# Expert tiles through a transposing DMA instead of load, TensorE transposes and copy, in a mixture-of-experts vision tower

## The chip, the cores and the metric

The kernel runs on one core of one Trainium2 chip. The metric is the device time of one execution in microseconds (us), as the median of several runs.

## What is computed

Two transformer-like layers over 16 images of 36 tokens (T = 576 tokens, D = 192 features). The first layer is a patch embedding, a state-space mixer and a mixture of 8 experts with one expert per token; the second is attention and a mixture of 8 experts with two per token plus one shared expert. The change is in the two mixtures:

```python
# first mixture: HID = 512, the best expert of each token
oe = silu(xe @ w1[e]) * (xe @ w2[e]) @ w3[e]
out = out.astype(jnp.bfloat16) * max_prob
# second mixture: I = 768, the best two of each token, and a shared expert
gate = jnp.minimum(xf @ W1, LIMIT); up = jnp.clip(xf @ W3, -LIMIT, LIMIT)
return jax.nn.silu(gate) * up @ W2
...
y = _expert(flat, w1s, w2s, w3s)
routed = jnp.einsum('etd,te->td', out_e, combine)
return (y + routed).reshape(B, T, D)
```

## The kernel before, in words

Each mixture is worked in tiles of 128 token rows that belong to one expert. Stage 1 (the first mixture, `L = 0` in the code) has 12 tiles of 2 chunks; a chunk is 256 of the hidden features (`CHUNK`). Stage 2 (`L = 1`) has 21 tiles of 3 chunks: tiles 0 to 4 (`lay.first` = 5) are the tokens in order for the shared expert, tiles 5 to 20 are routed ones. `Layer` (line 62) holds these counts.

A row in DRAM (`sorted0`, `sorted1`) has 512 bf16 columns (`ROW`), the float32 token split into high and low bf16 parts and padded, and behind them two float32 tags: where the result goes, and its weight. VectorE works out the slot of each token (`slots`, line 1404) and the expert of each tile (`tile_experts`, line 1425); POOL scatters the rows to their slots by indirect DMAs (`sort`, line 1064).

The order of the work is written out by hand for each engine, with counting semaphores between them. For tile n and chunk c, with q the running number of the chunk:

- ScalarE's queue loads the tile's rows into `xt` (`load_x`, line 902), two tiles ahead (`load_next`, line 913), behind VectorE's reading of the tags that lay in the same buffer. In stage 2 the first two routed tiles are loaded by POOL (line 1081), at the end of the sort.
- TensorE turns the rows by four transposes (`turn_x`, line 575; the instruction is line 584), during the tile before; ScalarE copies the result to `xT` (`turned_x`, line 908).
- TensorE multiplies gate and up (`gate_up`, line 597: five matmuls of 512 columns, shown at line 403), ScalarE takes Silu (line 944), VectorE clips (line 1350, stage 2 alone), multiplies (1355 or 1359) and splits into high and low (1362, 1364). TensorE turns the hidden features of chunk q-2 (`turn_h`, line 611; shown at 616), ScalarE copies them (921), and TensorE multiplies chunk q-3 with the down weights (`down`, line 620). Buffers alternate by twos.
- After the first chunk, VectorE moves the tags of tile n-1 to their place of use (`use_tags`, line 1335, lines 1340 and 1341) as soon as the scatter that used this place last is done, and reads those of tile n+1 (`read_tags`, line 1330). It scales a finished tile (`made`, line 1309), and POOL scatters it by token (`place`, line 1083, line 1086).

TensorE learns a tile's expert by a load of a register (`expert`, line 635; line 639), and the weights' addresses come from that register. In stage 1 all 12 loads stand ahead of the first tile. In stage 2 `sweep` (line 298) writes tiles 0 to 7 and 18 to 20 out and runs tiles 8 to 17 as a loop of five rounds with two tiles each; in the loop TensorE takes four experts out of one packed word (`four`, line 644), which `tile_experts` prepares with two operations of its own (lines 1436 and 1437). ScalarE and VectorE have such loops in both stages.

Beside this, SP loads the experts' weights (lines 336 to 353), and POOL splits them (`split`, line 1039). In stage 2 SP loads the last two experts when TensorE has turned two tiles (line 370), and POOL splits these two after the sort.

## Time and profile before

| | |
|---|---|
| median of 3 runs | 553.59 us (551.99 to 555.04) |
| the profiled execution | 552.25 us, of which 550.4 us are the span from the first to the last instruction |
| busy in the span | PE 404.3 (73%), PEld 272.2 (49%), DVE 405.5 (74%), ACT 206.4 (37%), POOL 255.3 (46%) us |
| granted TensorE clock | 0.882 of full speed in the mean |
| stage 1 and stage 2 | about 227 to 288 us and 388 to 550 us of the span |

PE is TensorE's matmuls, PEld its weight loads, DVE is VectorE, ACT is ScalarE, POOL is GpSimd; ACTq, SPq and POOLq are the queues on which these issue DMAs. Times are us from the start of the span, unless marked ns. L616 is line 616 of the kernel. A square bracket at the end of a row of the timeline is the idle time of the engine before it and what ended it. Matmuls overlap, so the distance between starts says more than their durations.

### The profile page before, as it was taken

Reading aid. Unit: us, or ns where it says so; the run is one execution under the profiler, and the core shown is the slowest. Engines: PE = TensorE matmul, PEld = TensorE weight load, DVE = VectorE, ACT = ScalarE, POOL = GpSimd, SP = SyncE. Lnnn points to the kernel's source line nnn. Section 1 sums busy time; section 2 is a strip of 40 time slices with the busy share of each in tenths; the row PEclk is TensorE's granted clock in tenths of the full one; section 3 lists DMA queues with packets and bytes.
Section 4 is the critical chain, followed back from the end, with each engine's and each line's share of the span. In section 5 each row is a group of like instructions: output and inputs, shape, how many; then the busy total and the mean of one; then the engine's idle time right before and its main releaser. Section 6 shows DMA issues by size and latency. Waiting matters only on the chain. (4 is left out here: it accounts for less than half of the span.)

```text
span 550.4 us, 8356 instructions
## 1 busy us (share of the span) xinstructions
PE 404.3 (73%) x2525; PEld 272.2 (49%) x2554; DVE 405.5 (74%) x860; ACT 206.4 (37%) x467; POOL 255.3 (46%) x183
## 2 busy tenths in 40 slices
PE   0756963857767764299955998788996699999880
PEld 0744741544446544156635663348753466666550
DVE  0368589799999976067858447787899988888782
ACT  1541346533653102045522522131452254455440
POOL 0069913555555691712238999761169411111120
PEclk9977786798999895599996799897898899999996
DMA  8985650000000016251115672641573121111003
GB/s 211 292 300 165 219 196 0 2 0 1 1 0 2 0 45 236 73 190 51 51 38 156 206 267 82 238 157 39 158 290 86 34 68 41 34 42 34 25 22 105
DMA packets 26945, 57.18 MB, mean 104 GB/s; under 512 B 4592, under 2 KB 15888, under 8 KB 26640
## 3 DMA queue, kind: packets, MB, share of 16 engines
q1 hardware_dynamic: 16208, 42.07, 22.9%
q10 hardware_dynamic: 8400, 9.89, 6.7%
q0 software_dynamic: 2304, 4.80, 2.7%
q8 instruction: 19, 0.31, 0.2%
q14 instruction: 14, 0.11, 0.1%
HBM read 50.10 MB, written 10.42 MB: 110 GB/s over the span
## 5 line engine op out<-in xcount | busy, mean ns | idle before, releaser
L403 PE MATMUL ps<-big 128*128 (+8 forms) x1381 | 262.7, 328 | 79.3 <-DVE big L1249 32.1
L403 PEld LDWEIGHTS ps<-big 128*128 128x128 bf16 (+4 forms) x1409 | 144.8, 114 | 153.7 <-issue 58.0
L1050 POOL TENSOR_TENSOR big<-big 128x1536 bf16<-128x1536 f32 (+3 forms) x34 | 72.3, 2128 | 45.3 <-DMA big<-in_ex 39.2
L1086 POOL DMA_INDIRECT by_token<-big,tag_to x28 | 28.0, 1001 | 130.1 <-DVE big L1323 88.8
L1105 POOL TENSOR_TENSOR big<-big 128x1152 f32<-128x1152 f32 x23 | 60.4, 2626 | 59.4 <-DVE big L1249 59.4
L944 ACT ACTIVATE big<-ps 128x256 f32<-128x256 f32 x87 | 33.4, 384 | 98.8 <-PE ps L403 78.2
L1249 DVE TENSOR_TENSOR_SCAN big<-big,ps 128x576 f32<-128x576 f32 x48 | 64.9, 1353 | 6.3 <-ACT big L878 0.6
L403 PE MATMUL ps<-big,ident 128*128 128x288 f32 x192 | 55.8, 438 | 1.0 <-DVE big L1282 1.0
L878 ACT ACTIVATE big<-big,negA 128x280 f32<-128x280 f32 x96 | 42.3, 517 | 30.5 <-DVE big L1249 30.5
L921 ACT ACTIVATE big<-ps 128x512 bf16<-128x512 bf16 x87 | 51.9, 597 | 4.4 <-PE ps L616 4.4
L1059 POOL TENSOR_TENSOR big<-land 64x768 bf16<-64x768 f32 (+1 forms) x34 | 44.7, 1316 | 2.8
L403 PEld LDWEIGHTS ps<-big,ident 128*128 128x128 f32 x192 | 36.9, 201 | 10.3 <-DVE big L1282 1.4
L1364 DVE TENSOR_TENSOR big<-big 128x256 bf16<-128x256 f32 x87 | 39.6, 455 | 3.0
L616 PE MATMUL ps<-identb,big 128*128 128x128 bf16 x348 | 33.6, 219 | 7.8 <-DVE big L1364 7.7
L1240 DVE TENSOR_TENSOR ps<-ps,big 128x576 f32<-128x576 f32 x48 | 35.6, 744 | 2.9 <-PE ps L403 2.8
L403 PE MATMUL ps<-xnT,big 96*128 96x288 f32 x96 | 33.5, 522 | 4.6 <-DVE big L1201 4.6
L616 PEld LDWEIGHTS ps<-identb,big 128*128 128x128 bf16 x348 | 25.0, 97 | 21.9 <-DVE big L1364 9.8
L1073 POOL DMA_INDIRECT sorted<-big,slot x18 | 17.2, 953 | 39.4 <-DVE slot L1420 34.6
L1362 DVE CAST big<-big 128x256 bf16<-128x256 f32 x87 | 31.6, 363 | 5.2 <-PE ps L616 1.0
L1355 DVE SCALAR_TENSOR_TENSOR big<-big 128x256 f32<-128x256 f32 x63 | 32.1, 510 | 2.2
L1350 DVE TENSOR_SCALAR big<-ps 128x256 f32<-128x256 f32 x63 | 26.6, 422 | 6.9 <-ACT big L944 6.4
L403 PEld LDWEIGHTS ps<-xnT,big 96*128 96x128 f32 x96 | 23.7, 252 | 13.8 <-DVE big L1201 5.9
(154 smaller groups left out, 432.7 us busy)
## 6 DMA issues: line engine op xcount, KB each, us to landing
big<-in_ex SPq DMA_DIRECT2D x9, 768.0 KB, 4.7
land<-in_ex SPq DMA_DIRECT2D x18, 384.0 KB, 3.1
big<-in_ex SPq DMA_DIRECT2D x9, 576.0 KB, 6.4
big<-in_ex SPq DMA_DIRECT2D x8, 512.0 KB, 4.5
land<-in_ex SPq DMA_DIRECT2D x16, 256.0 KB, 2.7
big<-sorted ACTq DMA_DIRECT2D x31, 129.0 KB, 2.1
big<-in_ex SPq DMA_DIRECT2D x8, 384.0 KB, 5.8
sorted<-in_blank SPq DMA_DIRECT2D x1, 2709.0 KB, 10.7
```

What stands on the lines that cost most here:

```text
L403: return nc.tensor.matmul(o_, l, r, start=start, stop=stop)
L616: last = nc.tensor.transpose(b[:, k, :], t.hb[:, r, k // 2, (k % 2) * P:(k % 2 + 1) * P], identb[:, :])
L878: last = nc.scalar.activation(dA[:, u % DECAY, j, :].rearrange("p (b t) -> p b t", b=HB)[:, :, 1:S], half(dtb[:, c, :], hf).rearrange("p ( ...
L921: nc.scalar.activation(t.hT[:, r].rearrange("p k m -> p (k m)"), ps[:, 2 + r, 0:CHUNK].bitcast(BF16), ACT.Copy).then_inc(sem(f"hT_done{L}" ...
L944: nc.scalar.activation(t.gs[:, r, :], ps[:, r, 0:CHUNK], ACT.Silu).then_inc(sem(f"silu_done{L}"), 1)
L1050: link(PV.tensor_tensor(wpair[L][:, e, lo:hi, 0], wf32[L][:, e, lo:hi], wpair[L][:, e, lo:hi, 1], ALU.subtract))
L1059: PV.tensor_tensor(wflat[L][64:128, e, at:at + lay.b], f[64:128], high[64:128], ALU.subtract).then_inc(sem("land_used"), 1)
L1105: PV.tensor_tensor(w, w, Cb[:, q * QUAD:(q + 1) * QUAD, :], ALU.mult).then_inc(sem("prod_done"), 1)
L1240: V.tensor_tensor(b, b, x2, ALU.mult).then_inc(sem("dbx_done"), 1)
L1249: V.tensor_tensor_scan(work[:, u % WORK, j:j + 2, :].rearrange("p s t -> p (s t)"), dA[:, u % DECAY, j:j + 2, :].rearrange("p s t -> p (s ...
L1355: V.scalar_tensor_tensor(t.hf[:, r, :], t.gs[:, r, :], SILU_LIMIT, t.up[:, r, :], ALU.min, ALU.mult).then_inc(sem(f"h_made{L}"), 1)
L1364: V.tensor_tensor(t.hb[:, r, 1, :], t.hf[:, r, :], t.hb[:, r, 0, :], ALU.subtract).then_inc(sem(f"h_split{L}"), 1)
```

## The change

- `load_x` issues a transposing DMA (`dma_start_transpose`) from the sorted rows straight to `xT`, and for routed tiles a second DMA for the 8 bytes of tags of each row. Tiles 0 and 1 are asked for ahead of the first tile, and tile n+1 (from tile 2 on) behind the first Silu of tile n. Before the first routed tile of stage 2 it waits for the sort. `xt`, `turn_x`, `turned_x` and `load_next` are gone, and POOL's two loads too.
- `gate_up` waits for the DMA, `read_tags` for the DMA of the tags.
- `sweep` writes out every tile in both stages. TensorE loads the experts' numbers in four groups of four, at the heads of tiles 3, 4, 5 and 6 of stage 2, those of tiles 5 to 8 first. `four` and the packed words are gone.
- SP's wait for two turned tiles becomes a wait for the first gate-and-up of stage 2.

```diff
@@ -70,9 +70,6 @@
         self.experts = E + shared
-        self.start = self.first + (3 if shared else 4)
         self.a, self.b, self.d = 2 * hid, hid, hid // P * D
@@ -220,7 +217,8 @@
                 self.row = self.rows[:, 0]
-                self.xt = carve(TAGGED).bitcast(BF16).rearrange("p (r c) -> p r c", r=2)
+                carve(-o % 8)
+                self.tag = carve(8).rearrange("p (r c) -> p r c", r=2)[:, :, 0:2]
                 self.xT = carve(2 * ROW // 2).bitcast(BF16).rearrange("p (r k m) -> p r k m", r=2, k=4)
@@ -232,7 +230,7 @@
-        tiles_cols = NT * TAGGED // 2 + TAGGED + ROW + 10 * CHUNK + 2 * D
+        tiles_cols = NT * TAGGED // 2 + 16 + ROW + 10 * CHUNK + 2 * D
         tl = (Tiles(Y0 - tiles_cols, 1), Tiles(Y0 + L1.cols, 2))
@@ -254,12 +252,11 @@
         slotf = sb("slotf", [TP, NT])
-        te_pairs = sb("te_pairs", [TP, 24])
         slot = sb("slot", [TP, 2, 2, NT], mybir.dt.uint32)
...
         tef = sb("tef", [TP, 24])
-        tei = sb("tei", [TP, 2, 2, 24], mybir.dt.int32)
+        tei = sb("tei", [TP, 2, 24], mybir.dt.int32)
         rounded = tl[0].up.bitcast(BF16)[:, :, 0:D]
@@ -295,18 +292,10 @@
-        def sweep(eng, L, step):
-            lay = LAYERS[L]
-            start = lay.start
-            for n in range(start):
-                step(n, n % 2)
-            rounds = (lay.tiles - start - 3) // 2
-            with eng.Fori(0, rounds) as i:
-                for t in range(2):
-                    step(2 * i + (start + t), (start + t) % 2)
-            for n in range(start + 2 * rounds, lay.tiles):
+        def sweep(L, step):
+            for n in range(LAYERS[L].tiles):
                 step(n, n % 2)
@@ -378,7 +367,7 @@
             load_experts(1, range(early, LATE))
-            sp.wait_ge(sem("tx_mm1"), 2)
+            sp.wait_ge(sem("gu_mm1"), 1)
             load_experts(1, range(LATE, L1.experts))
@@ -572,18 +561,6 @@
-                def turn_x(n, par):
-                    if L == 1 and isinstance(n, int) and n in (lay.first, lay.first + 1):
-                        pe.wait_ge(sem("ld_sorted"), 32)
-                    else:
-                        other = 16 if L == 1 and (not isinstance(n, int) or n > lay.first) else 0
-                        pe.wait_ge(sem(f"ld_xt{L}_{par}"), 8 * n + (16 - 8 * par - other))
-                    ge(pe, sem(f"xT_done{L}"), n)
-                    b = ps[:, 6, 0:ROW // 2].bitcast(BF16).rearrange("p (k m) -> p k m", k=4)
-                    for k in range(4):
-                        last = nc.tensor.transpose(b[:, k, :], t.xt[:, par, k * P:(k + 1) * P], identb[:, :])
-                    last.then_inc(sem(f"tx_mm{L}"), 1)
                 def w(kind, e, at, cols, part):
@@ -597,7 +574,7 @@
                     if c == 0:
-                        ge(pe, sem(f"xT_done{L}"), n + 1)
+                        pe.wait_ge(sem(f"ld_xt{L}_{par}"), 16 * (n // 2 + 1))
                     ge(pe, sem(f"silu_done{L}"), q - 1)
@@ -637,19 +614,9 @@
                             known[n] = 0 if n < lay.first else pe.value_load(
-                                tei[0:1, L, 0, n:n + 1], min_val=0, max_val=lay.experts - 1)
+                                tei[0:1, L, n:n + 1], min_val=0, max_val=lay.experts - 1)
                         return known[n]
                     return None
-                def four(n):
-                    word = pe.value_load(tei[0:1, L, 1, ds(n - 2, 1)], min_val=0, max_val=lay.experts ** 4 - 1)
-                    digits = []
-                    for _ in range(3):
-                        digits.append(pe.snap(word % lay.experts))
-                        word = pe.snap(word // lay.experts)
-                    return digits + [word]
-                in_loop = []
@@ -659,36 +626,27 @@
                     rank(1)
-                turn_x(0, 0)
                 def step(n, par):
-                    if isinstance(n, int) and n == lay.first and L == 1:
-                        pe.wait_ge(sem(f"te_ready{L}"), 1)
-                    if isinstance(n, int):
-                        recent = [expert(n - b) if n >= b else 0 for b in range(3)]
-                    else:
-                        if par == lay.start % 2:
-                            in_loop[:] = four(n)
-                        at = 2 + (par - lay.start) % 2
-                        recent = [in_loop[at], in_loop[at - 1], in_loop[at - 2]]
+                    if L == 1 and n >= lay.first - 2:
+                        if n == lay.first - 2:
+                            pe.wait_ge(sem("te_ready1"), 1)
+                        at = lay.first + 4 * (n - lay.first + 2)
+                        for m in range(at, min(at + 4, lay.tiles)):
+                            expert(m)
+                    recent = [expert(n - b) if n >= b else 0 for b in range(3)]
                     e = recent[0]
...
                         gate_up(n, par, c, e)
-                        if c == 0 and not (isinstance(n, int) and n == lay.tiles - 1):
-                            turn_x(n + 1, 1 - par)
                         if not isinstance(n, int) or q >= 2:
...
-                if L == 0:
-                    for n in range(lay.tiles):
-                        step(n, n % 2)
-                else:
-                    sweep(pe, L, step)
+                sweep(L, step)
                 Q = CH * lay.tiles
@@ -893,7 +851,6 @@
                 CH = lay.chunks
-                x_rows = xs_d[L].rearrange("(n p) c -> n p c", p=P)
                 o_rows = made_d.rearrange("(n p) c -> n p c", p=P)
@@ -901,20 +858,14 @@
-                    if isinstance(n, int) and (n >= lay.tiles or L == 1 and n in (lay.first, lay.first + 1)):
-                        return
-                    act.dma_start(t.xt[:, par, :].bitcast(F32), tile(x_rows, n)).then_inc(sem(f"ld_xt{L}_{par}"), 16)
-                def turned_x(n, par):
-                    act.wait_ge(sem(f"tx_mm{L}"), n + 1)
-                    nc.scalar.activation(t.xT[:, par].rearrange("p k m -> p (k m)"),
-                                         ps[:, 6, 0:ROW // 2].bitcast(BF16), ACT.Copy).then_inc(sem(f"xT_done{L}"), 1)
-                def load_next(n, par):
-                    if not (isinstance(n, int) and n < lay.first):
-                        act.wait_ge(sem(f"tag_read{L}"), n - (lay.first - 1))
-                    load_x(n + 2, par)
+                    if lay.first and n == lay.first:
+                        act.wait_ge(sem("sorted1"), 16 * lay.top * NT)
+                    act.dma_start_transpose(t.xT[:, par], xs_d[L].bitcast(BF16)[n * P:(n + 1) * P, 0:ROW]).then_inc(
+                        sem(f"ld_xt{L}_{par}"), 16)
+                    if n >= lay.first:
+                        ge(act, sem(f"tag_read{L}"), n - lay.first - 1)
+                        act.dma_start(t.tag[:, par, :], xs_d[L][n * P:(n + 1) * P, ROW // 2:TAGGED // 2]).then_inc(
+                            sem(f"ld_tag{L}_{par}"), 16)
@@ -927,14 +878,10 @@
                     act.wait_ge(sem("in_order"), 16)
-                    load_x(0, 0)
-                    load_x(1, 1)
                 if L == 0:
                     act.wait_ge(sem("sorted0"), 16 * NT)
-                    load_x(0, 0)
-                    load_x(1, 1)
-                turned_x(0, 0)
-                load_next(0, 0)
+                load_x(0, 0)
+                load_x(1, 1)
@@ -942,16 +889,14 @@
                         nc.scalar.activation(t.gs[:, r, :], ps[:, r, 0:CHUNK], ACT.Silu).then_inc(sem(f"silu_done{L}"), 1)
-                        if c == 0 and not (isinstance(n, int) and n == lay.tiles - 1):
-                            turned_x(n + 1, 1 - par)
+                        if c == 0 and 1 <= n < lay.tiles - 1:
+                            load_x(n + 1, 1 - par)
                         if not isinstance(n, int) or q >= 2:
                             turned_h(q - 2, r)
-                        if c == 1 and not (isinstance(n, int) and n == lay.tiles - 1):
-                            load_next(n + 1, 1 - par)
                         if c == CH - 1 and isinstance(n, int) and 2 <= n < lay.first + 2 and lay.first:
...
-                sweep(act, L, step)
+                sweep(L, step)
                 for q in range(CH * lay.tiles - 2, CH * lay.tiles):
@@ -1074,11 +1019,6 @@
                 pool.wait_ge(sem(f"sorted{L}"), 16 * lay.top * NT)
-                if L == 0:
-                    return
-                for n in range(lay.first, lay.first + 2):
-                    ge(pool, sem(f"tx_mm{L}"), n - 1)
-                    pool.dma_start(t.xt[:, n % 2, :].bitcast(F32), xs_d[L][n * P:(n + 1) * P]).then_inc(sem("ld_sorted"), 16)
@@ -1329,8 +1269,8 @@
-                    dve.wait_ge(sem(f"tx_mm{L}"), n + 1)
-                    V.tensor_copy(tags[:, par, :], t.xt[:, par, ROW:TAGGED].bitcast(F32)).then_inc(sem(f"tag_read{L}"), 1)
+                    dve.wait_ge(sem(f"ld_tag{L}_{par}"), 16 * ((n - lay.first) // 2 + 1))
+                    V.tensor_copy(tags[:, par, :], t.tag[:, par, :]).then_inc(sem(f"tag_read{L}"), 1)
@@ -1377,7 +1317,7 @@
                     read_tags(0, 0)
-                sweep(dve, L, step)
+                sweep(L, step)
                 use_tags(lay.tiles - 1, (lay.tiles - 1) % 2)
@@ -1431,11 +1371,7 @@
                 link(V.tensor_scalar(tef[:, 0:J], tef[:, 0:J], float(lay.experts - E - 1), None, ALU.add))
-                link(V.tensor_copy(tei[:, L, 0, lay.first:lay.tiles], tef[:, 0:J]))
-                link(V.scalar_tensor_tensor(te_pairs[:, 0:J - 1], tef[:, 1:J], float(lay.experts), tef[:, 0:J - 1], ALU.mult, ALU.add))
-                V.scalar_tensor_tensor(tei[:, L, 1, lay.first:lay.tiles - 3], te_pairs[:, 2:J - 1], float(lay.experts ** 2),
-                                       te_pairs[:, 0:J - 3], ALU.mult, ALU.add).then_inc(sem(f"te_ready{L}"), 1)
+                V.tensor_copy(tei[:, L, lay.first:lay.tiles], tef[:, 0:J]).then_inc(sem(f"te_ready{L}"), 1)
```

## Rows read from the trace of the kernel before

**Rows 1.** Windows, stage 2: us; PE, PEld, DVE, ACT, POOL busy (count); PEclk, DMA share, GB/s

```profile
447.00:513.00 66.00, 61.74 (x513) 40.87 (x520) 56.06 (x172) 33.34 (x76) 10.68 (x11) 1.00 0.16 45
```

**Rows 2.** Timeline of TensorE, one routed tile's end: start us, us, engine line op

```profile
460.33 0.39 PE L616 MATMUL ps<-identb,big 128*128 128x128 bf16 x4
...
462.18 0.39 PE L616 MATMUL ps<-identb,big 128*128 128x128 bf16 x4
...
465.01 0.39 PE L584 MATMUL ps<-identb,big 128*128 128x128 bf16 x4
...
465.23 0.39 PE L616 MATMUL ps<-identb,big 128*128 128x128 bf16 x4
```

**Rows 3.** Line 639, 512 to 514 us: count, duration ns, first and last start

```profile
L639 PEldq TENSOR_LOAD <-tei x3: 302/303/303, 512.1 to 513.4; - x3
```

**Rows 4.** Timeline behind the loop: TensorE and ScalarE

```profile
514.60 1.28 PE L403 MATMUL ps<-big 128*128 x4 [1.66 <-issue]
...
515.92 0.38 ACT L944 ACTIVATE big<-ps 128x256 f32<-128x256 f32 x1 [2.81 <-PE ps L403]
```

**Rows 5.** Timeline, stage 2: first Silu of tiles 7 and 20

```profile
446.27 0.38 ACT L944 ACTIVATE big<-ps 128x256 f32<-128x256 f32 x1 [1.14 <-PE ps L403]
...
528.38 0.38 ACT L944 ACTIVATE big<-ps 128x256 f32<-128x256 f32 x1 [1.73 <-PE ps L403]
```

**Rows 6.** Timeline, stage 1: first Silu of tiles 2, 3 and 11

```profile
240.61 0.38 ACT L944 ACTIVATE big<-ps 128x256 f32<-128x256 f32 x1 [1.22 <-PE ps L403]
...
245.88 0.38 ACT L944 ACTIVATE big<-ps 128x256 f32<-128x256 f32 x1 [0.97 <-PE ps L403]
...
277.81 0.38 ACT L944 ACTIVATE big<-ps 128x256 f32<-128x256 f32 x1 [1.02 <-issue]
```

**Rows 7.** Timeline, stage 1: POOL's scatters and VectorE's tag move

```profile
277.70 0.96 POOL L1086 DMA_INDIRECT by_token<-big,tag_to  x1 [2.77 <-DVE big L1327]
...
280.12 0.15 DVE L1340 COPY tag_w<-tags 128x1 f32<-128x1 f32 x1 [0.45 <-DMA by_token<-big,tag_to]
...
281.36 0.96 POOL L1086 DMA_INDIRECT by_token<-big,tag_to  x1 [2.70 <-DVE big L1327]
```

**Rows 8.** Page, parts 3 and 6: DMA queue (packets, MB, share); issues (KB, us to landing)

```profile
q10 hardware_dynamic: 8400, 9.89, 6.7%
...
big<-sorted ACTq DMA_DIRECT2D x31, 129.0 KB, 2.1
```

**Rows 9.** DMA issues of 234-236, 238-240, 394-398 and 398-401 us, in this order

```profile
big<-sorted ACTq DMA_DIRECT2D x1, 129.0 KB, 6.0
...
big<-sorted ACTq DMA_DIRECT2D x1, 129.0 KB, 3.0
...
big<-sorted ACTq DMA_DIRECT2D x1, 129.0 KB, 9.1
...
big<-sorted ACTq DMA_DIRECT2D x1, 129.0 KB, 6.6
```

**Rows 10.** Groups by line and form: count, busy us, mean ns, idle before

```profile
L1323 DVE TENSOR_SCALAR big<-ps,tag_w 128x192 f32<-128x192 f32 x16 | 6.6, 413 | 2.5 <-issue 2.5
...
L1340 DVE COPY tag_w<-tags 128x1 f32<-128x1 f32 x28 | 4.2, 149 | 5.8 <-DMA by_token<-big,tag_to 5.8
```

**Rows 11.** Timeline, stage 2: first Silu of tile 1

```profile
398.37 0.38 ACT L944 ACTIVATE big<-ps 128x256 f32<-128x256 f32 x1 [0.56 <-PE ps L403]
```

**Rows 12.** Timeline of VectorE, first chunks of tiles 2 and 3, and beside POOL

```profile
406.46 0.41 DVE L1350 TENSOR_SCALAR big<-ps 128x256 f32<-128x256 f32 x1
...
411.46 0.41 DVE L1350 TENSOR_SCALAR big<-ps 128x256 f32<-128x256 f32 x1
...
413.92 2.69 DVE L1355 SCALAR_TENSOR_TENSOR big<-big 128x256 f32<-128x256 f32 x1
```

**Rows 13.** Timeline of VectorE, two chunks of a routed tile

```profile
461.18 0.43 DVE L1350 TENSOR_SCALAR big<-ps 128x256 f32<-128x256 f32 x1
...
462.80 0.42 DVE L1350 TENSOR_SCALAR big<-ps 128x256 f32<-128x256 f32 x1
```

## The prediction

> **What bounds the kernel now.** I read the windows first, then the timeline of the two expert stages, then their DMAs. Through most of stage 2 TensorE is busy nearly without a gap (61.74 of 66 us, granted clock 1.00), and VectorE comes close behind with 56.06 us [rows 1]. A tile there has three chunks. A chunk takes TensorE 1.85 us (460.33 to 462.18), and the four transposes of the next tile's x add 0.22 us, the distance from their start to the next instruction (465.01 to 465.23) [rows 2]. So a tile costs TensorE 5.77 us. But from 462.18 to 465.23 there are 3.05 us where 2.07 belong: 0.98 us at the head of the loop. Behind the loop three register loads run from 512.1 to 513.4 [rows 3], and TensorE stands still for 1.66 us [rows 4]. From the first Silu of tile 7 to that of tile 20 it is 82.11 us, 6.32 a tile [rows 5], although 5.77 would do.
>
> Stage 1 has two chunks a tile, 2 x 1.85 + 0.22 = 3.92 us; tiles 3 to 11 take 31.93 us, 3.99 each [rows 6]. Another loop is nearly as long there: POOL scatters one tile 3.66 us after the other (277.70, 281.36), and VectorE already waits 0.45 us for the scatter at 280.12 before it may move the tags [rows 7]. It would bound a tile at about 3.7 us.
>
> **The x rows.** Removed per tile: a plain load issued nearly two tiles ahead, 0.22 us of TensorE and one ScalarE copy. The copy is worth nothing by itself, since ScalarE waits for matmuls in both stages. Added: a transposing DMA of the same bytes straight to xT, issued after the first Silu of the tile before. That is what matters most. The transfer must land and five matmuls must run before the next tile's first Silu, which follows their start by 1.32 us (514.60 to 515.92) [rows 4]. So a tile can't be shorter than X + 1.35 us, X being the time from issue to landing. Before, this wait was spread over nearly two tiles and X did not matter.
>
> X is in no row. From below: a plain load of the same bytes takes 2.1 us [rows 8]; with a little more for the issue I take 2.2. From above: the queue of these loads moved 8400 packets in 6.7% of 16 engines' 550.4 us, 70 ns each [rows 8]. The destination has four blocks of 128 columns, so each of the 128 rows falls into four pieces of 256 bytes: 32 pieces an engine instead of 8. At the full 70 ns that is 1.7 us more, X = 3.8. If transposing costs more than a packet's price, X has no upper bound here; plain loads took up to 9.1 us beside other traffic [rows 9]. I take 3.2: small pieces should cost less than the mean packet, but hardly a quarter of it.
>
> Stage 1 with X = 3.2: the period is the larger of 3.7 and 4.55, against 3.99. The start loses too. Its transposes and copies are gone, but the load of tile 2 is now issued at about 235 to 236, when the last expert's weights fill the DMAs. Plain loads of such stretches took 6.0 and then 3.0 us, and were in by about 242 [rows 9]; the load of tile 2 was out before that traffic until now. Tile 2's Silu would be near 242 + 1.35 = 243.3 instead of 240.61, tile 3's at 247.8 instead of 245.88 [rows 6]: +1.9 us. Eight more tiles at 4.55 - 3.99 add 4.5. Stage 1: +6.4 us.
>
> The Trainium skill (VectorE: DVE Perf Modes, The three transpose paths) gives 390 ns for a 128x128 bf16 transpose on TensorE and 1309 ns through the DMA; four blocks one after another would be an estimate of 5.2 us, which points to the slow rival below, while its TensorE figure is far above the 0.22 us that four blocks take here.
>
> **The tags.** 28 small DMAs (12 and 16 routed tiles) follow the x rows on ScalarE's queue, beside its idle time. VectorE reads tags in the step in which they are requested, with a store and its next chunk queued behind. They land at least one issue after the x rows, VectorE gets there some 2 us after the Silu, so it will wait over 1 us. Then come the copy, the scaling of 0.41 us [rows 10] and the next multiplication, and only the matmuls of the next tile's second chunk wait for these. That allows a tile of about X + 1.1, less than the X + 1.35 of the x rows, so I cost the wait at nothing. Its cover is the x wait: if tags land much later than x, VectorE sets the period instead.
>
> **Stage 2, tiles 0 to 6.** The start is VectorE's: it finishes the slots before its first chunk, so an earlier first matmul buys nothing. The two pair operations dropped from the tile table give 0.4 us. The load of tile 2 moves behind the first Silu of tile 1, 398.37 [rows 11], where two experts' weights are in flight. Plain loads issued in 394 to 398 and 398 to 401 took 9.1 and 6.6 us [rows 9], so it lands at 406 to 407 and VectorE starts the tile near 407.9 instead of 406.46 [rows 12]: +1.5. The register loads now come in four bursts of four, before tiles 3, 4, 5 and 6. Three cost 1.66 us of idle TensorE at 0.65 us apart; four cost 2.3. Tile 3 thus reaches VectorE at 415.6 instead of 411.46. Then POOL splits the last two experts, and one VectorE operation takes 2.69 us [rows 12]; time lost in that stretch counts for a third, and it ends about a microsecond earlier, as POOL no longer issues two x loads. I put +1.0 behind it; the burst of tile 4 lies under VectorE. The burst of tile 5 shows by 0.9, since VectorE has a chunk in hand, that of tile 6 by 2.8, as TensorE's 5.55 + 2.3 stand against a VectorE tile of 5.0 before (406.46 to 411.46). With 0.3 for tile 7: +5.0 us.
>
> **Stage 2, tiles 7 to 20.** No loop heads and no late register loads. TensorE alone would need 5.55 a tile. VectorE needs 3 x 1.62 (461.18 to 462.80) [rows 13], plus a scaling of 0.41 and three tag operations of about 0.15 [rows 10]: 5.7. So the transposes' 0.22 us are worth next to nothing here; VectorE is late next. I take 5.75: 13 x 5.75 = 74.8 instead of 82.1, -7.3 us, and +0.3 in the drain for VectorE's lag. X + 1.35 = 4.55 doesn't bind. The unrolled code of ScalarE and VectorE costs and gives nothing; both queues had spare time. Stage 2: 5.0 - 7.3 + 0.3 = -2.0 us.
>
> **Sum.** +6.4 - 2.0 = +4.4 us on the profiled execution, 552.25 to 556.6. That one was 1.3 us under the median of 553.59, within the spread of the three; so I forecast 558.0 for the median.
>
> **Rivals.** All are spread by about 3 us by how much of the four bursts shows. (1) The transposing DMA is about as fast as the plain one, X = 2.2 to 2.8. With X = 2.3 stage 1 is bound by the scatter loop: +0.8 at tile 3, 8 x (3.73 - 3.99) = -2.1, with stage 2 -3.3 us, so 550.3; were most bursts covered too, 547.5. With X = 2.8 it is +0.5, 554. For it: equal bytes. Against it: four times the pieces. It decides below X = 2.6, where X + 1.35 falls under today's 3.99. The Trainium skill (Advanced Engine Details and Errata, X-Bar Transpose (TRN2)) says that transpose DMAs are as fast as regular ones; by that rule this rival would be the result, and no row here has such a DMA. (2) The forecast, X from 2.8 to 3.8: 554 to 564. (3) The transposition costs microseconds of its own, X above 3.8. X = 4: stage 1 +14, in all +12, 565.6. X = 5: stage 1 +23, and from X = 4.4 on the x rows bound stage 2 too (6.35 against 5.75 for 13 tiles, +8), near +30, 583. For it: packets of 70 ns are already dear. Against it: only 128 KB.
>
> **Chances.** The first 0.30 (faster 0.18, same 0.10, slower 0.02), the second 0.42 (0.02, 0.15, 0.25), the third 0.28, all slower. Same is within 0.5%, 2.8 us, about what a measurement can tell from no change. Together 0.20, 0.25 and 0.55. The range goes from the fast case with part of the bursts covered, 549, to the middle of the slow case, 578; about 0.05 lies below and 0.13 above.
>
> **What would show it.** Right: TensorE in stage 1 idles before each tile's first matmul, released by the DMA, for about 0.8 us; landings of some 3.2 us; even distances of 5.7 to 5.8 us after tile 7; gaps of 1 to 2.3 us before tiles 3, 5 and 6; a late tile 2 in both stages. Wrong: landings near 2.2 or above 4; TensorE waiting for VectorE that waits for tags; bursts of loads without a gap.

## The result, and the profile after

The kernel after takes 576.56 us in the median of 4 runs (574.47 to 577.24), against 553.3 for the kernel before: a ratio of 1.040, 95% interval [1.036, 1.044]. The forecast was 558.0. The sign held; the size, +23 us instead of +4.4, did not. The profiled execution has a span of 575.4 us, 25.0 over that of before. The medians in this document are over all runs of a kernel, and the ratios leave out the runs in a slower state that executions fall into whatever the kernel: two of ten of the plain rows, one of six of "two ahead, behind the copy", and two of four of "behind the copy", whose other two took 573.52 and 566.12 us.

I read the timeline of ScalarE first: the first Silus of tiles 3 and 11 of stage 1, then of tiles 1, 7 and 20 of stage 2.

```profile
251.82 0.38 ACT L891 ACTIVATE big<-ps 128x256 f32<-128x256 f32 x1 [0.98 <-PE ps L392]
...
291.80 0.38 ACT L891 ACTIVATE big<-ps 128x256 f32<-128x256 f32 x1 [1.55 <-PE ps L392]
...
411.49 0.38 ACT L891 ACTIVATE big<-ps 128x256 f32<-128x256 f32 x1 [0.70 <-PE ps L392]
...
467.38 0.38 ACT L891 ACTIVATE big<-ps 128x256 f32<-128x256 f32 x1 [0.97 <-PE ps L392]
...
553.21 0.38 ACT L891 ACTIVATE big<-ps 128x256 f32<-128x256 f32 x1 [0.97 <-PE ps L392]
```

Set beside [rows 5, 6, 11] they divide the 25 us:

| stretch | before | after | difference | forecast |
|---|---|---|---|---|
| up to tile 3 of stage 1 | 245.88 | 251.82 | +5.9 | +1.9 |
| tile 3 to tile 11 | 31.93 | 39.98 | +8.1 | +4.5 |
| to tile 1 of stage 2 | 120.56 | 119.69 | -0.9 | 0 |
| tile 1 to tile 7 | 47.90 | 55.89 | +8.0 | +5.0 |
| tile 7 to tile 20 | 82.11 | 85.83 | +3.7 | -7.3 |
| behind it | 22.0 | 22.2 | +0.2 | +0.3 |

Every stretch of expert tiles is worse than forecast, the first three of them by 3 to 4 us each and the last by 11. TensorE, busy for 61.74 of 66 us before [rows 1], now has gaps there (windows, columns as in that group):

```profile
447.00:513.00 66.00, 55.38 (x411) 33.52 (x412) 48.54 (x148) 23.94 (x55) 6.92 (x8) 0.94 0.21 41
```

Was it the landing? The DMA issues give the median of all transposing ones, then of one in steady stage 1 (issued at 271.2) and the one for tile 2 (issued at 236.9); last field, us from issue to landing:

```profile
big<-sorted ACTq DMA_TRANSPOSE x33, 2.8
...
big<-sorted ACTq DMA_TRANSPOSE x1, 3.3
...
big<-sorted ACTq DMA_TRANSPOSE x1, 7.1
```

Most of the steady ones were 3.1 to 3.3 in stage 1 (one was 4.4) and 2.6 to 2.8 in stage 2, where 3.2 was forecast. The landing was right in size. What I had not looked at is in the timeline of one stage 1 tile:

```profile
271.24 0.38 ACT L891 ACTIVATE big<-ps 128x256 f32<-128x256 f32 x1 [1.60 <-PE ps L392]
271.24 1.21 ACTq L863 DMA_TRANSPOSE big<-sorted  x1
271.26 1.79 PE L392 MATMUL ps<-big 128*128 x11
...
272.49 0.59 ACTq L867 DMA_DIRECT2D big<-sorted  x1
...
273.13 0.60 ACT L872 ACTIVATE big<-ps 128x512 bf16<-128x512 bf16 x1 [1.51 <-issue]
...
273.86 0.72 PE L392 MATMUL ps<-big 128*128 x6 [0.59 <-ACT big L872]
...
274.74 1.28 PE L392 MATMUL ps<-big 128*128 x5 [0.16 <-DMA big<-sorted]
```

ACTq is ScalarE's sequencer, and in all these timelines its instructions go one after the other. It spends 1.21 us issuing the transposing DMA and 0.59 on the tag DMA. From the Silu to the end of both are 1.84 us, and the copy of the turned h (L872) stands behind them, 1.51 us late. TensorE's down projection waits 0.59 us for that copy; for the x rows it then waits only 0.16. The page has the sum: the copy is idle for 39.0 us "<-issue", and by the view of its line TensorE waits for it 29 times, 22.0 us in all. For the rows TensorE waits 20.5 us in 6 waits, but 14.4 of them ahead of the first tile, where the kernel before waited 13.8 too. The second row, VectorE waiting for the tags, is as large; 12.0 us of it are one wait ahead of the first tile, and a kernel below takes the rest away without any gain in the steady tiles (columns: busy us, mean ns, idle before it and what ended it):

```profile
L872 ACT ACTIVATE big<-ps 128x512 bf16<-128x512 bf16 x87 | 51.9, 597 | 50.6 <-issue 39.0
...
L1273 DVE COPY tags<-big 128x2 f32<-128x2 f32 x28 | 4.7, 169 | 36.7 <-DMA big<-sorted 36.7
```

By line, the issues took (ns, minimum, median and maximum):

```profile
L863 ACTq DMA_TRANSPOSE big<-sorted x33: 1205/1207/2820, 228.2 to 546.8; - x33
...
L867 ACTq DMA_DIRECT2D big<-sorted x28: 590/592/1553, 229.5 to 548.1; - x28
```

and in the kernel before:

```profile
L906 ACTq DMA_DIRECT2D big<-sorted x31: 334/344/451, 227.1 to 511.3; - x31
```

The maximum is at tile 2 of stage 1, where the weights fill the DMAs (0.87 busy from 236 to 240 us). The issue itself takes 2.82 us there, the copy waits 3.12, TensorE 2.72 for the copy and then 2.42 for the rows:

```profile
236.92 2.82 ACTq L863 DMA_TRANSPOSE big<-sorted  x1
...
239.78 0.59 ACTq L867 DMA_DIRECT2D big<-sorted  x1
240.42 0.60 ACT L872 ACTIVATE big<-ps 128x512 bf16<-128x512 bf16 x1 [3.12 <-issue]
...
241.16 0.68 PE L392 MATMUL ps<-big 128*128 x6 [2.72 <-ACT big L872]
...
244.26 1.03 PE L392 MATMUL ps<-big 128*128 x2 [2.42 <-DMA big<-sorted]
```

These matmuls then run slowly. TensorE had been busy for 0.68 of the 4 us before 244, and the window behind it shows a granted clock of 0.50, the lower of its two levels (1.2 GHz):

```profile
244.00:247.00 3.00, 2.74 (x11) 1.33 (x12) 1.22 (x4) 0.38 (x1) 0.00 (x0) 0.50 0.00 0
```

So the Silu of tile 2 comes 2.35 us behind the first of them (244.26 to 246.61), not 1.32 [rows 4].

The queue's packets, against 8400 in 6.7% [rows 8]:

```profile
q10 hardware_dynamic: 25920, 10.15, 8.7%
```

17,520 more, for 33 transposing DMAs and the tags.

### The profile page after: what moved, and what is told of

Read it like the earlier page. It is cut to its first block and busy times, and to the rows that moved or that the text cites. A ratio compares the mean times of both kernels' runs of the same rounds, so it can differ in the third digit from the quotient of the medians.

```text
span 575.4 us, 7867 instructions
## 1 busy us (share of the span) xinstructions
PE 408.8 (71%) x2421; PEld 263.6 (46%) x2421; DVE 403.8 (70%) x856; ACT 190.5 (33%) x434; POOL 254.5 (44%) x181
## 3 DMA queue, kind: packets, MB, share of 16 engines
q10 hardware_dynamic: 25920, 10.15, 8.7%
## 5 line engine op out<-in xcount | busy, mean ns | idle before, releaser
L392 PE MATMUL ps<-big 128*128 (+8 forms) x1409 | 272.2, 335 | 116.0 <-DVE big L1189 31.7
L872 ACT ACTIVATE big<-ps 128x512 bf16<-128x512 bf16 x87 | 51.9, 597 | 50.6 <-issue 39.0
L392 PE MATMUL ps<-big,ident 128*128 128x288 f32 x192 | 57.6, 450 | 1.0 <-DVE big L1222 1.0
L392 PEld LDWEIGHTS ps<-big,ident 128*128 128x128 f32 x192 | 38.6, 210 | 11.0 <-DVE big L1222 1.4
L1304 DVE TENSOR_TENSOR big<-big 128x256 bf16<-128x256 f32 x87 | 41.4, 476 | 3.0
L593 PEld LDWEIGHTS ps<-identb,big 128*128 128x128 bf16 x348 | 26.7, 100 | 28.0 <-DVE big L1304 8.7
L1302 DVE CAST big<-big 128x256 bf16<-128x256 f32 x87 | 32.8, 377 | 3.0
L1273 DVE COPY tags<-big 128x2 f32<-128x2 f32 x28 | 4.7, 169 | 36.7 <-DMA big<-sorted 36.7
## 6 DMA issues: line engine op xcount, KB each, us to landing
sorted<-in_blank SPq DMA_DIRECT2D x1, 2709.0 KB, 10.5
big<-in_xtok ACTq DMA_DIRECT2D x1, 1728.0 KB, 11.8
```

The lines of the kernel that those rows point to most:

```text
L392: return nc.tensor.matmul(o_, l, r, start=start, stop=stop)
L593: last = nc.tensor.transpose(b[:, k, :], t.hb[:, r, k // 2, (k % 2) * P:(k % 2 + 1) * P], identb[:, :])
L872: nc.scalar.activation(t.hT[:, r].rearrange("p k m -> p (k m)"), ps[:, 2 + r, 0:CHUNK].bitcast(BF16), ACT.Copy).then_inc(sem(f"hT_done{L}" ...
L1302: V.tensor_copy(t.hb[:, r, 0, :], t.hf[:, r, :]).then_inc(sem(f"h_high{L}"), 1)
L1304: V.tensor_tensor(t.hb[:, r, 1, :], t.hf[:, r, :], t.hb[:, r, 0, :], ALU.subtract).then_inc(sem(f"h_split{L}"), 1)
```

## The experiments

Three theories. **Q**: ScalarE's in-order queue is held by the two issues, and the copy of the turned h comes late through it. **L** (X in the first expectations): the landing of the transposing DMA (or its traffic) sets the tile, as the prediction had it. **B**: the bursts of register loads cost more than the unrolling gives. The distances are between first Silus, in the profiled execution, of which there is one for each kernel. Each ratio is to runs of the kernel before made beside that kernel's, whose medians were 553.2 to 555.9 us. Stage 1 is the same in SyncE issues and tags at once as in after, and comes out 1.1 us shorter in both, so differences of a microsecond between two rows say little.

| kernel | median us | ratio to before, 95% | stage 1, tiles 3 to 11 | stage 2, 1 to 7 | 7 to 20 |
|---|---|---|---|---|---|
| before | 553.3 | | 31.9 | 47.9 | 82.1 |
| after | 576.56 | 1.040 [1.036, 1.044] | 40.0 | 55.9 | 85.8 |
| plain rows | 552.49 | 0.995 [0.990, 0.999] | 32.4 | 52.9 | 76.3 |
| behind the copy | 574.49 | (no interval) | 39.4 | 54.8 | 83.7 |
| unrolled alone | 549.83 | 0.989 [0.980, 0.998] | 31.4 | 52.8 | 75.1 |
| the same, single loads | 549.08 | 0.990 [0.985, 0.995] | 31.9 | 47.8 | 77.9 |
| after, single loads | 575.35 | 1.036 [1.029, 1.043] | 39.5 | 51.3 | 86.7 |
| SyncE issues | 563.25 | 1.014 [1.009, 1.020] | 38.9 | 55.8 | 74.0 |
| two tiles ahead | 568.15 | 1.022 [1.018, 1.027] | 37.3 | 55.1 | 83.7 |
| hold alone | 569.75 | 1.029 [1.023, 1.034] | 39.5 | 54.8 | 85.1 |
| tags at once | 565.11 | 1.017 [1.012, 1.022] | 38.9 | 54.5 | 76.5 |
| two ahead, behind the copy | 541.89 | 0.976 [0.970, 0.982] | 32.2 | 46.8 | 75.1 |
| the same, SyncE issues | 540.89 | 0.977 [0.972, 0.982] | 30.6 | 47.0 | 75.2 |
| the same, plain | 541.04 | 0.975 [0.970, 0.979] | 30.4 | 46.7 | 75.1 |

**Plain rows.** After, with a plain DMA of the same bytes; the rows reach the matmuls unturned.

```diff
-act.dma_start_transpose(t.xT[:, par], xs_d[L].bitcast(BF16)[n * P:(n + 1) * P, 0:ROW])
+act.dma_start(t.xT[:, par].rearrange("p k m -> p (k m)").bitcast(F32), xs_d[L][n * P:(n + 1) * P, 0:ROW // 2])
```

> The changed kernel with a plain DMA of the same bytes in the place of each transposing one, into the same buffer, with the same waits; the rows are not turned, so the experts are fed other numbers. Theory Q (ScalarE's queue is held by the issues, 1.21 us for the transposing DMA and 0.59 for the tags, so the copy behind them is late and TensorE waits for it): the hold falls to about 0.34 + 0.59 us, stage 1 to about 4.0 us a tile from 4.86, stage 2 to about 5.8 from 6.45, in all near 556. Theory X (the landing of 3.2 us bounds the tile): landing 2.1, stage 1 about 3.9, stage 2 unchanged at 6.45, in all near 563. Theory B (the unrolling with its bursts of register loads lost the time): nothing changes, near 574.

24 us go with the transposing alone; the order, the tags' DMAs and the bursts stay. So the price is the transposing DMA's, but both its landing (2.1 us here) and its issue (0.33) have changed. The distances came as Q had them, 4.05 and 5.87 us a tile; by L stage 2 would have stayed at 6.45. The queue's packets, against 25,920 with the transposing:

```profile
q10 hardware_dynamic: 12720, 10.15, 7.5%
```

**Behind the copy.** After, with the load of the next tile moved behind the first copy of the turned h.

```diff
-    load_x(n + 1, 1 - par)      # ahead of turned_h(q - 2, r)
+    load_x(n + 1, 1 - par)      # behind it
```

> The changed kernel with ScalarE issuing the next tile's DMAs behind its copy of the hidden features instead of ahead of it. Q: the copy is on time, TensorE's 0.6 us wait for it in each tile goes; the next chunk's Silu is then up to 1 us late instead, so stage 2 gains about 0.3 us a tile, 4 to 8 us less in all, 569 to 573. X: the rows land 0.6 us later, stage 1 goes from 4.86 to 5.4 and stage 2 is unchanged: 583. B: no change, 576.

Nearly nothing in stage 1. The copy is in time now (263.14, no wait), yet TensorE stands still before the next tile's first matmul at 266.67, 3.6 us behind the issue at 263.09. The profile puts the wait down to "issue", but nothing else is missing there than the rows.

```profile
262.87 0.38 ACT L891 ACTIVATE big<-ps 128x256 f32<-128x256 f32 x1 [1.92 <-PE ps L392]
...
263.09 1.21 ACTq L863 DMA_TRANSPOSE big<-sorted  x1
263.14 0.59 ACT L872 ACTIVATE big<-ps 128x512 bf16<-128x512 bf16 x1
264.34 0.59 ACTq L867 DMA_DIRECT2D big<-sorted  x1
...
266.67 1.28 PE L392 MATMUL ps<-big 128*128 x5 [1.25 <-issue]
```

In stage 1 the landing is a second bound, close behind the hold. In stage 2 it is the landing of the tags:

```profile
484.75 0.17 DVE L1273 COPY tags<-big 128x2 f32<-128x2 f32 x1 [1.61 <-DMA big<-sorted]
...
485.50 1.28 PE L392 MATMUL ps<-big 128*128 x5 [1.53 <-DVE big L1290]
```

VectorE waits for the tags, and TensorE for VectorE. Four tiles between 7 and 14 take 7.1 to 8.0 us so, with waits for tags of 1.6 to 2.7, where most others take 5.7 to 6.1. By its time this run decides nothing between Q and L: L had said 583 us with 5.4 a tile in stage 1 (it is 4.9), and Q 569 to 573.

**Two tiles ahead.** After, with three xT buffers and the load issued two tiles ahead, still before the copy.

```diff
-    if c == 0 and 1 <= n < lay.tiles - 1:
-        load_x(n + 1, 1 - par)
+    if c == 0 and n < lay.tiles - 2:
+        load_x(n + 2, par)      # xT[:, n % 3], three buffers
```

> The changed kernel with three buffers for turned rows and each tile's DMA issued two tiles ahead, as the plain load was; ScalarE still issues all. X alone: stage 1 falls from 4.85 to 3.8 us a tile, 12 us less and some 4 more for tile 2 of either stage, about 560. Q: the hold of 1.86 us, the copy of 0.6, the down matmuls of 0.7 and gate-and-up with 1.32 still make a ring of about 4.6 us in stage 1, and stage 2 stays at 6.4 to 6.6; only tile 2's waits go, about 568 to 570.

The mirror image: a landing has nearly two tiles' time and no steady tile waits for it any more, nor does VectorE for tags (one wait of 12.1 us is left of the 36.7); tile 2 of stage 1 comes after 5.0 us instead of 9.7. But the steady tiles still take 4.8 us, in stage 2 6.4, with the same late copy. Only the last distance of stage 1, tile 10 to 11, is 3.70, and there no load is left to issue:

```profile
269.13 1.21 ACTq L863 DMA_TRANSPOSE big<-sorted  x1
...
270.38 0.59 ACTq L867 DMA_DIRECT2D big<-sorted  x1
...
271.01 0.60 ACT L872 ACTIVATE big<-ps 128x512 bf16<-128x512 bf16 x1 [1.51 <-issue]
...
271.75 0.72 PE L392 MATMUL ps<-big 128*128 x6 [0.59 <-ACT big L872]
```

**Hold alone.** Plain rows, with two more tag-sized DMAs on ScalarE's queue per routed tile: the hold without transposing (the rows unturned, as before).

```diff
+for k in range(2):
+    act.dma_start(spare[:, 2 * (21 * L + n) + k, :], xs_d[L][n * P:(n + 1) * P, ROW // 2:TAGGED // 2])
```

> The kernel of plain rows (no row is turned, the experts are fed other numbers) with two more tag-sized DMAs a routed tile on ScalarE's queue, whose data nobody reads: the queue is held for 0.34 + 3 x 0.6 us, about 2.1, but the rows land in 2.1 us. Q: stage 1 at 4.8 or more, stage 2's routed tiles at 6.5 or more, in all about 576. X: like the plain rows, 552 to 554.

```profile
263.97 0.33 ACTq L864 DMA_DIRECT2D big<-sorted  x1
...
264.33 0.46 ACTq L868 DMA_DIRECT2D big<-sorted  x1
...
264.82 0.94 ACTq L871 DMA_DIRECT2D spare<-sorted  x2
...
265.80 0.60 ACT L876 ACTIVATE big<-ps 128x512 bf16<-128x512 bf16 x1 [1.46 <-issue]
...
266.54 0.68 PE L393 MATMUL ps<-big 128*128 x6 [0.55 <-ACT big L876]
```

The landing of the rows is 2.1 us, no row is transposed, and all three distances come out within 1.1 us of those of after. So the hold suffices for the loss in the steady tiles. It brings back 17 of the 24 us in the medians, where I had expected nearly all (about 576). The profiled execution is 12.0 us shorter than that of after: 4.7 are in tile 2 of stage 1 (5.0 us here against 9.7), 3.5 in the attention stretch (below) and 2.3 in the three distances.

**SyncE issues.** After, with the transposing DMAs of tiles 6 to 20 of stage 2 issued by SyncE, and the tags still by ScalarE.

```diff
+for n in range(6, L1.tiles):
+    sp.wait_ge(sem("gu_mm1"), L1.chunks * (n - 1) + 1)
+    sp.dma_start_transpose(tl[1].xT[:, n % 2], xs_d[1].bitcast(BF16)[n * P:(n + 1) * P, 0:ROW])
```

> The changed kernel with SP issuing the transposing DMAs of tiles 6 to 20 of stage 2 at the same moment (after the first gate-and-up of the tile before); the tags stay with ScalarE, so its queue is held for 0.6 us a tile instead of 1.86. Stage 1 is as it was. Q: stage 2 runs at 5.7 to 5.8 us a tile behind tile 7 instead of 6.4 to 6.6, 9 to 10 us less in all, about 566. X (the landing time, unchanged here): no change, 576.

Same DMAs, same moment, another queue: tiles 7 to 20 fall from 85.8 to 74.0 us, and stage 1, untouched, stays. The landings stay too, at 2.5 to 2.7 us in most tiles. In stage 2 this separates Q from L and from traffic. The Trainium skill (DMA: Bandwidth & Descriptors, Issuing engines are not separate DMA queues) says that issuing from several engines saves only the sequencer's time, "usually small relative to the DMA itself". Here that time, 1.21 us beside a landing of 2.6 to 2.8, was worth 11.8 us over 13 tiles, so in this kernel it was not small.

**Tags at once.** After, with stage 2's tags in one DMA; in that stage only 1.21 us of the hold remain.

```diff
-act.dma_start(t.tag[:, par, :], xs_d[L][n * P:(n + 1) * P, ROW // 2:TAGGED // 2])   # per tile
+act.dma_start(t.tag, xs_d[1][n * P:].rearrange("(n p) c -> p n c", p=P)[:, :, ROW // 2:TAGGED // 2])   # once
```

> The changed kernel with the tags of all routed tiles of stage 2 in one DMA at the first of them; stage 1 is as it was. The hold falls from 1.86 to 1.24 us a tile, and VectorE's waits for tags go. Q: the copy is late by 0.6 us less, stage 2 at 5.8 to 5.9 us a tile, 8 us less in all, 568. If the transposing issue alone decides: under 2 us less.

The 16 small DMAs of 1 KB were worth 9.3 us: 5.8 us in most tiles instead of 6.4. The first 1.2 us of the hold are nearly covered: the copy still comes 0.88 us late, but from tile 7 on TensorE waits for it 0.9 us in all, against 9.3 us in after. The tag DMA's 0.6 are what TensorE waits for. VectorE's waits for tags went here too, but two tiles ahead they had gone without the tiles getting shorter.

**Unrolled alone,** with and without bursts, and **after with single loads**. Before, with the loops unrolled (nothing else of the change), first with the bursts, then with each expert's number loaded when its tile comes:

```diff
-with eng.Fori(0, rounds) as i:
-    for t in range(2):
-        step(2 * i + (start + t), (start + t) % 2)
+for n in range(lay.tiles):
+    step(n, n % 2)
```

> The kernel before with its loops written out and with the four bursts of four register loads, the rows as before (load, TensorE transposes, copy). By my prediction's terms: the loop heads and late loads give 7.2 us back, the bursts cost 3.7 to 5, so about 550 (549 to 552). If the bursts are what cost the changed kernel its time (B): over 560.

> The kernel before with its loops unrolled, each expert's number loaded singly when its tile comes (no bursts), and nothing else of the change. The kernel before with the unrolling and the bursts gave 549.8 us, ratio 0.989. If the bursts cost what their rows show (three bursts of four loads ahead of tiles 5 to 7 of stage 2, about 2 us each beside what a single load costs), this gives 545 to 549 us and stage 2 stays at 5.8 us a tile. If the loads are hidden either way, the ratio is 0.989 again, within 0.003.

> The changed kernel with each register load at the head of its own tile in place of four bursts of four. By my terms the bursts before tiles 3, 5 and 6 go: 3 to 5 us less, 572. B: over 15 us less. If TensorE's wait for the rows covers the loads anyway: no change, 576.

The bursts do show, as "issue" waits of TensorE in the unrolled kernel:

```profile
418.87 1.28 PE L396 MATMUL ps<-big 128*128 128x512 bf16 x5 [1.92 <-issue]
...
443.05 1.28 PE L396 MATMUL ps<-big 128*128 x5 [1.62 <-issue]
```

They cost 4.9 us between tiles 1 and 7 (52.8 against 47.9), and the unrolling gives 7.0 between 7 and 20 (75.1 against 82.1): both close to the forecast. Single loads give back 5.0, but then each of the later tiles takes 5.99 instead of 5.78, 2.8 us in all. In the kernel after they give 4.6 and take 0.9 (I had expected 572 us, and 575.35 came), and the ratio does not tell the two apart. B is out as the cause. For the unrolled kernel with single loads I had expected 545 to 549 us, or the ratio of 0.989 again if the loads were hidden either way. The ratio is 0.990, but the distances show that the loads are hidden neither way, only paid elsewhere. In its profiled execution the attention stretch is 3.6 us shorter (below).

**The two bounds together.** If hold and landing (of the rows in stage 1, of the tags in stage 2) bound a tile at nearly the same length, each cure by itself moves little and both together move much. So: single loads, each stage's tags by one DMA, three buffers, two tiles ahead, and behind the copy; then the same with SyncE issuing tiles 6 to 20 of stage 2, one tile ahead; then that with plain DMAs.

```diff
-    load_x(n + 1, 1 - par)      # ahead of turned_h(q - 2, r)
+    load_x(n + 2, par)          # behind turned_h(q - 2, r), three buffers
-    act.dma_start(t.tag[:, par, :], xs_d[L][n * P:(n + 1) * P, ROW // 2:TAGGED // 2])   # per tile
+    act.dma_start(t.tag[:, 0:lay.routed, :], rows[:, :, ROW // 2:TAGGED // 2])          # once a stage
```

> The kernel after with single loads, the tags of each stage by one DMA, three buffers, and ScalarE issuing each transposing DMA two tiles ahead and behind the copy of the turned h. Theory Q (ScalarE's queue is held by the issues ahead of the copy): the hold falls from 1.86 to 1.21 us a tile and stands where only the next Silu waits for it, so stage 1 falls from 4.8 to 3.9 to 4.4 us a tile and stage 2 to 5.6 to 5.9; 550 to 558 us. Theory L (the landing of the transposing DMA, or its traffic, sets the tile): the landing has two tiles' time here and did so with ScalarE issuing ahead of the copy (4.8 us), so only traffic is left of it, and stage 1 stays at 4.6 or more; 563 us or more.

> The same, and SyncE issues the transposing DMAs of tiles 6 to 20 of stage 2 (one tile ahead). Theory Q: stage 2 runs at 5.6 us a tile, as with SyncE issuing before; 548 to 555 us, some 1 to 3 us under the kernel whose ScalarE issues them all. Theory L: as there, 560 us or more.

> The same as the one with SyncE issuing, but with plain DMAs of the same bytes in place of the transposing ones: the rows are not turned, so the experts' products are of other numbers; the instructions and waits are the same. What it gains over its transposing twin is what the transposing itself still costs once the tags are one DMA and the issues stand behind the copy. Theory Q: 545 to 551 us, and at most 4 us under its twin, nearly all of it in stage 1 where 0.9 us of hold a tile goes. Theory L: 10 us or more under its twin.

541 us, 2.4% under before and 6% under after, with all 33 transposing DMAs in it. All three lie below what I expected of Q (550 to 558, 548 to 555, 545 to 551), while the distances of the first lie within it (4.02 and 5.78 us a tile); some of the rest is the attention stretch below. In the kernel with SyncE the issue and the copy stand so in stage 1:

```profile
262.83 0.38 ACT L892 ACTIVATE big<-ps 128x256 f32<-128x256 f32 x1 [0.98 <-PE ps L397]
262.85 1.79 PE L397 MATMUL ps<-big 128*128 x11
263.06 1.22 ACTq L865 DMA_TRANSPOSE big<-sorted  x1
263.11 0.59 ACT L873 ACTIVATE big<-ps 128x512 bf16<-128x512 bf16 x1
...
264.70 1.79 PE L397 MATMUL ps<-big 128*128 x11
```

The copy no longer waits and TensorE has no gap: 3.71 us a tile, the 2 x 1.85 us of its two chunks without the 0.22 of the transposes. Who issues in stage 2 no longer matters (75.1 and 75.2), and the plain twin gains nothing (541.04): arranged so, transposing by DMA costs no time that these runs can show. In stage 2 TensorE is busy again:

```profile
440.00:506.00 66.00, 64.86 (x510) 41.43 (x518) 60.98 (x184) 29.68 (x69) 11.56 (x12) 1.00 0.21 50
```

Not all of the 12.0 us between the spans 550.4 and 538.4 comes from the tiles: 3.7 lie in the attention ahead of stage 2, where nothing was edited (between the same two ScalarE operations 10.87 us before, 7.13 here). Windows of before and then of the kernel with SyncE, over nearly the same work:

```profile
341.00:354.50 13.50, 11.06 (x59) 4.50 (x61) 11.06 (x13) 3.09 (x6) 12.56 (x9) 0.87 0.76 265
```

```profile
341.00:350.60 9.60, 9.33 (x59) 3.74 (x60) 8.71 (x13) 3.06 (x7) 9.18 (x6) 1.00 0.78 276
```

Before, VectorE and TensorE take longer for the same counts, at a granted TensorE clock of 0.87 instead of 1.00, beside POOL's splitting of weights. The last three kernels, the hold alone and the unrolled one with single loads (7.1 to 7.6 us between the same two operations, against 10.5 to 11.1 in the others) have the short form. What decides it I have not tried, nor whether it goes with the kernel at all: each kernel has one profiled execution, and that of the hold alone is the fastest of its four, 4.6 us under their median. Without it the gain is some 8 us. Against the unrolled kernel with single loads, which has it too, it is 8.2 us in the medians, of which the three distances hold 4.8.

## Why the prediction was wrong in size

- **The failed step** is in the part on the tags: 28 small DMAs "follow the x rows on ScalarE's queue, beside its idle time", and in the price of the transposing issue, for which I took 0.1 us ("a little more for the issue") and only as a part of X. I took ScalarE to have time, as it has on average (37% busy before), and priced the issues at nothing for what stands behind them. I had asked when the data land, and not what is queued behind the instruction that asks for them. Behind it is the copy that TensorE waits for. The hold is 1.84 us. Without 1.5 of it tiles 7 to 20 are 11.8 us shorter (SyncE issues, where 0.35 for the tags is left), and without it and the landing tiles 3 to 11 of stage 1 are 8 us shorter.
- **X = 3.2 us** was right in size: 3.1 to 3.3 in stage 1, 2.6 to 2.8 in stage 2, 2.8 in the median. The reason was not, and that is luck. I had put 1.0 us on 24 more pieces an engine. The pieces are there: 13,200 packets more than with plain rows for 33 DMAs, 25 an engine and DMA. But by the shares of the queue (8.7% of 575.4 us and 7.5% of 550.2, on 16 engines) each of them took about 11 ns, an estimate, so 0.3 us in all. The issue grew by 0.87 us (1.21 against 0.34); from its end to the landing it is 1.4 to 2.1 us, against 1.8 for a plain load. The rival of a slow transposition fell. The Trainium skill (VectorE: DVE Perf Modes, The three transpose paths) gives 1309 ns for a 128x128 block through the DMA; four one after another would be an estimate of 5.2 us, and the trace disagrees with 2.8. The Trainium skill (Advanced Engine Details and Errata, X-Bar Transpose (TRN2)) says that transpose DMAs are as fast as regular ones; 2.8 against 2.1 us is near that for the landing, but 1.21 against 0.34 for the issue is not.
- **Stage 1's period**: forecast 4.55 from X, measured 4.8 to 4.9 from the hold. The landing bound exists (behind the copy), so this term was mis-sized by 3.6 us over eight tiles, for a reason I didn't have. 1.2 of these are in one tile (280.93 to 286.99), where the issue of the tag DMA took 1.55 us instead of 0.59.
- **Tile 2 of stage 1**: forecast 243.3, was 246.61. I used plain landings of 6.0 and 3.0 us [rows 9]; this one took 7.1, and its issue 2.82. That puts the landing at 244.0 instead of 242, and the stretch at a granted clock of 0.50 behind it adds 1.0 us (2.35 us from the first matmul to the Silu, where I had 1.35).
- **Stage 2 up to tile 7**: the bursts came as forecast (+4.9 alone). Of the other 3.1 us the hold has 1.9 (54.8 for the hold alone, 52.9 for the plain rows); the last 1.1 (55.9) went with the transposing, but is no more than two profiled executions of the same work differ by.
- **Stage 2 from tile 7**: the unrolling's -7.3 is right in itself (-7.0 alone), and was taken by the hold, 6.60 us a tile instead of 5.78.
- **The signs I had given**: "VectorE waits for tags" appeared, 36.7 us of it, and I had named it a mark of being wrong; but in after it was no bound: two tiles ahead it was gone, and the tiles were no shorter. My reason for costing it at nothing, that the x rows cover it, did not hold in general: behind the copy it set four tiles of stage 2.

## What to carry to other kernels

Price a DMA twice: from issue to landing for whoever uses the data, and its issue itself for whatever stands behind it on the engine that issues it; a busy share of 37% says nothing about an instruction that others wait for. Put the issue behind the instructions that others need, early enough in another buffer for the landing, and join small DMAs into one. When one cure moves nothing, look for a second bound of the same length before dropping the theory, and try both cures together.

## What I had not expected of the hardware

- A transposing DMA of 128x512 bf16 holds the sequencer that issues it for 1.21 us on ScalarE and 1.19 on SyncE, a plain one of the same bytes for 0.34; beside DMAs 0.87 busy it was 2.82.
- The 1 KB tag DMA took 0.59 us to issue right behind a transposing one, 0.46 behind a plain one, and 0.35 alone.
- Under the same issue the landing was 3.1 to 3.3 us in stage 1 and 2.6 to 2.8 in stage 2. What sets the difference stayed open; it is not the stage, as in the kernel with two tiles ahead most of stage 1's were 2.6 to 2.8.
